# A ternary product that takes its layernorm afterwards: scale on the product, mean in the weights

### What does this kernel compute?

```python
def _layernorm(x, axis=-1, eps=1e-05):
    m = jnp.mean(x, axis=axis, keepdims=True)
    v = jnp.var(x, axis=axis, keepdims=True)
    return (x - m) / jnp.sqrt(v + eps)

# ternary ffn
def ste_quantize(w):
    scale = jnp.maximum(jnp.mean(jnp.abs(w)), EPS)
    return jnp.clip(jnp.round(w / scale), -1.0, 1.0)
w_ternary = ste_quantize(weight)
scale = jnp.maximum(jnp.mean(jnp.abs(weight)), EPS)
ffn = jnp.einsum('bsi,oi->bso', x, w_ternary * scale)

x = x + attention_over_heads(_layernorm(x))   # 3 products 256x256, small products per token, 2 products
x = x + ffn(_layernorm(x))                    # 1 product 256x256
x = x + bidirectional_mingru(_layernorm(x))   # 4 layers x 2 directions, 2 products and a scan each
x = x + gelu_mlp(_layernorm(x))               # 256 -> 1024 -> 256
```

### Which lines change?

The transpose takes x2 itself. During preparation the column means of the ternary weights are subtracted from them (an all-ones product on TensorE, a multiply-add on VectorE), so that the product of x2 with them is free of the row's mean; the row's scale is applied where the product is added to x2. The piece `n2` on ScalarE and two GpSimd operations a tile (mean times -1, that times the scale) go. All entries of `TIMES` are new.

```diff
     "pe": {
-        "A": {"t1": 2.272, "qk": 3.057, "v": 3.272, "t2": 13.295, "w1": 15.328, "w2": 17.282, "t3": 19.907,
-              "ffn": 21.13, "t4": 22.927},
+        "A": {"t1": 2.7683, "qk": 3.2569, "v": 3.377, "t2": 13.9388, "w1": 15.8001, "w2": 17.6532, "t3": 20.0381,
+              "ffn": 21.0679, "t4": 23.3413},
...
     "act": {
-              "g3": 12.74, "t2": 14.131, "w1": 16.212, "n2": 18.804, "t3": 20.178, "n3": 22.192, "t4": 22.462},
+              "g3": 13.1385, "t2": 14.234, "w1": 15.9718, "t3": 19.9739, "n3": 21.6925, "t4": 22.9101},
...
     "dve": {
-              "wr": (6.676, 7.347), "rmsa": 9.424, "at1": 10.317, "at": 11.189, "rmsc": 13.383, "x2": 17.696,
-              "bn2": 17.809, "mv2": 18.281, "x3": 20.612, "bn3": 21.088, "mv3": 21.177},
+              "wr": (6.489, 7.2564), "rmsa": 7.9884, "at1": 9.9635, "at": 11.1984, "rmsc": 13.0365, "x2": 17.4932,
+              "bn2": 17.76, "mv2": 18.265, "x3": 20.6206, "bn3": 20.6449, "mv3": 20.7084},
...
@@ -274,7 +278,6 @@
         b_st = sb("b_st", 2, 6)
         b_mv = sb("b_mv", 2, 2)
         b_rs = sb("b_rs", 2, 2)
-        n2 = sb("n2", D)
         n2T = sb("n2T", C, P)
         n3 = sb("n3", D)
         xm = sb("xm", NJ, D)
@@ -319,8 +322,8 @@
             ("r2", NJ, nc.gpsimd), ("at1", NJ, nc.vector), ("at", NJ, nc.vector), ("ms3", NJ, nc.scalar), ("r3a", NJ, nc.gpsimd), ("r3", NJ, nc.gpsimd), ("gf", NJ, nc.scalar),
             ("at2", NJ, nc.vector), ("xa", NJ, nc.gpsimd), ("t2", NJ, nc.tensor), ("e2", NJ, nc.scalar),
             ("w1", NJ, nc.tensor), ("gelu", NJ, nc.scalar), ("w2", NJ, nc.tensor), ("x2", NJ, nc.vector),
-            ("bn2", NJ, nc.vector), ("mv2", NJ, nc.vector), ("neg2", NJ, nc.gpsimd), ("rs2a", NJ, nc.gpsimd), ("rs2b", NJ, nc.gpsimd),
-            ("rs2", NJ, nc.gpsimd), ("n2", NJ, nc.scalar), ("t3", NJ, nc.tensor), ("e3", NJ, nc.scalar), ("ffn", NJ, nc.tensor),
+            ("bn2", NJ, nc.vector), ("mv2", NJ, nc.vector), ("rs2a", NJ, nc.gpsimd), ("rs2", NJ, nc.gpsimd),
+            ("t3", NJ, nc.tensor), ("e3", NJ, nc.scalar), ("ffn", NJ, nc.tensor),
             ("x3", NJ, nc.vector), ("bn3", NJ, nc.vector), ("mv3", NJ, nc.vector), ("neg3", NJ, nc.gpsimd), ("rs3a", NJ, nc.gpsimd),
             ("rs3b", NJ, nc.gpsimd), ("rs3", NJ, nc.gpsimd), ("n3", NJ, nc.scalar), ("t4", NJ, nc.tensor),
             ("e4", NJ, nc.scalar))}
@@ -346,7 +349,7 @@
         N_LD_A, N_LD_M, N_LD_F = 6, 2, 2
         prep = sem("prep")
         prep_act, prep_pe = sem("prep_act"), sem("prep_pe")
-        N_PREP = 17
+        N_PREP = 18
 
         x_v = x.rearrange("(s j p) f -> s p j f", p=P, j=NT)
         out_v = out.rearrange("(s j p) f -> s p j f", p=P, j=NT)
@@ -458,8 +461,8 @@
 
             def a_x2(s, j):
                 pool.wait_ge(A["mv2"].sem, A["mv2"].at(s, j))
-                pool.wait_ge(A["n2"].sem, A["n2"].at(s, j - 1))
-                affine_one(b_rs[:, 0], b_mv[:, 0], LN_ADD, A["neg2"], A["rs2a"], A["rs2b"], A["rs2"], s, j)
+                pool.wait_ge(A["x3"].sem, A["x3"].at(s, j - 1))
+                inv_sqrt(b_rs[:, 0, 0:1], b_mv[:, 0, 1:2], 1, LN_ADD, A["rs2a"], A["rs2"], s, j)
 
             def a_x3(s, j):
                 pool.wait_ge(A["mv3"].sem, A["mv3"].at(s, j))
@@ -562,12 +565,6 @@
                 nc.scalar.activation(g3f[:, :], g3_row, ACT.Copy, scale=r3[:, 1:2], bias=1.0)\
                     .then_inc(A["gf"].sem, 1)
 
-            def a_n2(s, j):
-                act.wait_ge(A["rs2"].sem, A["rs2"].at(s, j))
-                act.wait_ge(A["t3"].sem, A["t3"].at(s, j - 1))
-                nc.scalar.activation(n2[:, :], x2[:, j % 2], ACT.Identity, scale=b_rs[:, 0, 0:1],
-                                     bias=b_rs[:, 0, 1:2]).then_inc(A["n2"].sem, 1)
-
             def a_n3(s, j):
                 act.wait_ge(A["rs3"].sem, A["rs3"].at(s, j))
                 act.wait_ge(A["t4"].sem, A["t4"].at(s, j - 1))
@@ -662,7 +659,7 @@
                     .then_inc(Fv["hid"].sem, 1)
 
             run_all(act, "act", {"xn": a_xn, "t1": a_t1, "relu": a_relu, "v": a_v, "exp": a_exp, "sqa": a_sqa,
-                                 "sqb": a_sqb, "g3": a_g3, "t2": a_t2, "w1": a_w1, "n2": a_n2, "t3": a_t3,
+                                 "sqb": a_sqb, "g3": a_g3, "t2": a_t2, "w1": a_w1, "t3": a_t3,
                                  "n3": a_n3, "t4": a_t4, "z": m_tz, "h": m_th, "a": m_a, "norm": m_norm,
                                  "back": m_back, "f_n": f_n, "f_t": f_t, "f_g": f_g})
 
@@ -712,6 +709,12 @@
             step(nc.vector.tensor_scalar(above, w_flat, tern[:, 2:3], tern[:, 1:2], ALU.is_gt, ALU.mult))
             step(nc.vector.tensor_scalar(w_flat, w_flat, tern[:, 3:4], tern[:, 1:2], ALU.is_lt, ALU.mult))
             step(nc.vector.tensor_tensor(w_flat, above, w_flat, ALU.subtract))
+
+            dve.wait_ge(prep_pe, 2)
+            for c in range(C):
+                last = nc.vector.scalar_tensor_tensor(w12f[:, 2, c], pf[1][:, 0:D], -1.0 / D, w12f[:, 2, c],
+                                                      ALU.mult, ALU.add)
+            step(last)
             step(nc.vector.memset(tern[:, 0:1], 0.0))
             assert done[0] == N_PREP, done
 
@@ -825,7 +828,7 @@
                 dve.wait_ge(A["w2"].sem, A["w2"].at(s, j))
                 dve.wait_ge(A["xa"].sem, A["xa"].at(s, j))
                 dve.wait_ge(A["x3"].sem, A["x3"].at(s, j - 2))
-                dve.wait_ge(A["n2"].sem, A["n2"].at(s, j - 2))
+                dve.wait_ge(A["t3"].sem, A["t3"].at(s, j - 2))
                 nc.vector.tensor_tensor(x2[:, j % 2], xa[:, j], product["w2"], ALU.add).then_inc(A["x2"].sem, 1)
 
             def a_bn2(s, j):
@@ -842,7 +845,9 @@
                 dve.wait_ge(A["ffn"].sem, A["ffn"].at(s, j))
 
                 dve.wait_ge(M["keep"].sem, M["keep"].at(s + -1, j))
-                nc.vector.tensor_tensor(xm[:, j], x2[:, j % 2], product["ffn"], ALU.add).then_inc(A["x3"].sem, 1)
+                dve.wait_ge(A["rs2"].sem, A["rs2"].at(s, j))
+                nc.vector.scalar_tensor_tensor(xm[:, j], product["ffn"], b_rs[:, 0, 0:1], x2[:, j % 2], ALU.mult, ALU.add)\
+                    .then_inc(A["x3"].sem, 1)
 
             def a_bn3(s, j):
                 dve.wait_ge(A["x3"].sem, A["x3"].at(s, j))
@@ -933,6 +938,10 @@
 
             pe.wait_ge(prep, 3)
             nc.tensor.matmul(a1[:, 0:1], ones[:, :], tern[:, 0:1], start=True, stop=True).then_inc(prep_pe, 1)
+            pe.wait_ge(prep, 16)
+            for c in range(C):
+                last = nc.tensor.matmul(pf[1][:, 0:D], ones[:, :], w12f[:, 2, c], start=c == 0, stop=c == C - 1)
+            last.then_inc(prep_pe, 1)
 
             pe.wait_ge(prep, N_PREP)
 
@@ -1005,8 +1014,8 @@
                              [w12f[:, 1, c] for c in range(C)], A["w2"])
 
             def a_t3(s, j):
-                pe.wait_ge(A["n2"].sem, A["n2"].at(s, j))
-                transpose_tile("t3", n2, s, j, A["e3"])
+                pe.wait_ge(A["x2"].sem, A["x2"].at(s, j))
+                transpose_tile("t3", x2[:, j % 2], s, j, A["e3"])
 
             def a_ffn(s, j):
                 pe.wait_ge(A["e3"].sem, A["e3"].at(s, j))
```

More of the change, by code:

```diff
@@ new lines @@
+        "M": {"z": (0.4003, 1.3607), "h": (0.7473, 1.3798), "turn": (3.3452, 3.358), "back": (4.8049, 4.8159)},
+        "S": {"fuse": ((32.1435, 32.2486, 32.665, 32.6854), (52.4004, 52.4277, 52.5892, 52.6673)),
+              "f_t": ((36.3123, 37.2174), (54.6306, 55.1838)),
+              "f_g": ((37.5526, 38.1538, 40.3055, 41.1089, 42.2349, 42.4797, 44.0581, 45.1926), (55.7689, 56.7615,
+             56.9165, 57.4116, 59.1762, 59.6724, 60.8351, 61.7379)),
+              "f_o": ((46.7371, 47.0047, 48.4469, 48.973), (63.6737, 64.8605, 66.4583, 68.0024))},
@@ L120 @@
     },
     "act": {
[3 rows of a table removed]
[L125 to L129, removed]
[3 rows of a table added]
+              "norm": (3.7275, 3.8572, 3.8625, 3.9056), "back": (4.5125, 4.5159)},
+        "S": {"f_n": ((32.7619, 32.8974, 33.2689, 33.5264), (52.8646, 53.2536, 53.4246, 53.6197)),
+              "f_t": ((37.026, 37.2084), (54.2413, 54.6647)),
+              "f_g": ((37.7425, 37.9022, 40.4335, 41.4815, 42.1035, 43.6283, 44.5439, 45.4062), (55.9948, 56.5115,
+             58.2571, 58.8638, 59.611, 61.1184, 61.3454, 62.5555))},
@@ L130 @@
     },
     "dve": {
[3 rows of a table removed]
-        "M": {"nb": 1.532, "clip": 1.75, "scan": (2.006, 2.05), "stat": (2.688, 2.779, 3.046, 3.067), "mean": 3.103},
-        "S": {"ln1": (-37.454, -19.875), "x4": ((32.014, 32.423), (52.129, 52.292)), "f_ln": (32.538, 52.453),
-              "out": ((46.055, 47.166, 47.936, 48.405), (64.256, 65.355, 66.312, 67.951))},
[3 rows of a table added]
+        "M": {"nb": 1.4607, "clip": 1.6413, "scan": (1.7722, 1.8596), "stat": (2.6396, 2.6959, 2.7181, 2.8341),
+              "mean": 3.1165},
+        "S": {"ln1": (-37.6859, -19.9341), "x4": ((32.3297, 32.4586), (52.0403, 52.1717)),
+              "f_ln": (32.4771, 52.2128),
```

(9 more changed lines are left out.)

### Where does the old version spend its time?

The page is one execution under the profiler, slowest core; times in us unless marked ns, Lnnn a source line. Parts: engine busy times, 40 slices in busy tenths (PEclk is TensorE's granted clock), DMA queues, the critical chain, the costliest instruction groups (busy, mean ns, idle before and its releaser), DMA issues.

```text
span 4681.3 us, 67634 instructions
## 1 busy us (share of the span) xinstructions
PE 4394.0 (94%) x18178; PEld 2791.9 (60%) x18178; DVE 4270.6 (91%) x6809; ACT 3073.5 (66%) x5691; POOL 3103.6 (66%) x3620
## 2 busy tenths in 40 slices
PE   3678999999999999999999999999999999999998
PEld 1345656666665666666566665666666566666665
DVE  7999999999999999999999999999999999998442
ACT  2456677666677666767766676776666766666553
POOL 4767777676777677677776777777677776766210
PEclk7789999999999999999999999999999999999999
DMA  2000000000000000000000000000000000000000
GB/s 85 5 5 5 5 10 10 4 7 10 11 10 10 11 1 11 10 10 10 10 7 4 11 10 11 10 10 2 10 11 10 10 11 10 1 14 1 10 5 10
DMA packets 35685, 47.63 MB, mean 10 GB/s; under 512 B 1440, under 2 KB 34336, under 8 KB 34848
## 3 DMA queue, kind: packets, MB, share of 16 engines
q1 hardware_dynamic: 34368, 39.09, 2.6%
q10 hardware_dynamic: 864, 3.35, 0.2%
HBM read 25.66 MB, written 16.78 MB: 9 GB/s over the span
## 4 chain that ended last, share of the span: by engine, by line
PE 47%; DVE 34%; issue 16%; POOL 1%; ACT 1%; DVEq 0%; DMA 0%; ACTq 0%; POOLq 0%
PE ph L1035 9%; PE pz L1035 9%; PE pf L967 8%; DVE prod L783 7%; DVE gh L876 6%; PE tu L1054 6%; PE a L967 5%; DVE prod L755 4%; PE pf L1091 4%; DVE m_st L883 3%; DVE wv L791 3%; PE tu L967 3%; PE tu L1065 3%; DVE kv L767 2%; DVE ga L867 2%
## 5 line engine op out<-in xcount | busy, mean ns | idle before, releaser
L442 POOL TENSOR_TENSOR prod_g<-ve,qk 128x512 f32<-128x512 f32 x512 | 859.4, 1698 | 70.6 <-DVE qk L742 67.5
L411 POOL TENSOR_TENSOR m_rs<-m_mv,consts 128x4 f32<-128x4 f32 x256 | 69.1, 270 | 1031.7 <-DVE m_mv L891 1031.7
L876 DVE TENSOR_TENSOR_SCAN gh<-ga,gh 128x512 f32<-128x512 f32 x512 | 735.1, 1473 | 10.1 <-DVE ga L867 6.9
L1035 PE MATMUL pz<-hs,wgru 128*128 128x512 f32 x1536 | 724.5, 594 | 0.0
L1035 PE MATMUL ph<-hs,wgru 128*128 128x512 f32 x1536 | 723.2, 593 | 0.0
L407 POOL TENSOR_TENSOR r<-r,neg_half 128x16 f32<-128x16 f32 (+1 forms) x256 | 703.1, 2746 | 20.0
L611 ACT ACTIVATE ga<-pz,bz_half 128x512 f32<-128x512 f32 x512 | 352.9, 689 | 482.6 <-PE pz L1035 481.6
L633 ACT ACTIVATE mn<-tu,m_rs 128x256 f32<-128x256 f32 x1024 | 506.6, 563 | 176.1 <-POOL m_rs L415 176.0
L791 DVE TENSOR_REDUCE wv<-prod 128x128 f32<-128x2048 f32 x256 | 583.5, 2279 | 3.9
L783 DVE TENSOR_TENSOR prod<-qk,kv 128x2048 f32<-128x2048 f32 x256 | 584.6, 2284 | 0.4
L640 ACT ACTIVATE hs<-tu,cols 128x512 f32<-128x512 f32 x512 | 374.0, 785 | 211.9 <-PE tu L1065 211.6
(11 more groups left out here) (118 smaller groups left out, 8973.3 us busy)
## 6 DMA issues: line engine op xcount, KB each, us to landing
xa<-in_x SPq DMA_DIRECT2D x32, 512.0 KB, 4.1
out_x<-xf SPq DMA_DIRECT2D x32, 512.0 KB, 4.4
wgru<-in_wgru SPq DMA_DIRECT2D x1, 4096.0 KB, 24.1
ff<-in_ff ACTq DMA_DIRECT2D x2, 1024.0 KB, 12.4
wqkv<-in_wqkv SPq DMA_DIRECT2D x1, 768.0 KB, 7.9
w12f<-in_w12f ACTq DMA_DIRECT2D x1, 768.0 KB, 8.9
wfuse<-in_wfuse SPq DMA_DIRECT2D x1, 512.0 KB, 24.8
rows<-in_rows ACTq DMA_DIRECT2D x1, 392.0 KB, 3.4
```

The source lines that it names most:

```text
L442: nc.gpsimd.tensor_tensor(first_d[:, d], v_dh[:, d].unsqueeze(2).broadcast_to([P, 2, HD, H]), k_eh.unsqueeze(1).broadcast_to([P, 2, HD, H] ...
L876: nc.vector.tensor_tensor_scan(h_t, a_t, h_t, 0.0, ALU.mult, ALU.subtract)\
L1035: last = nc.tensor.matmul(zh[z][:, :], wgru[:, v, z, i, c * P:(c + 1) * P], src[:, i], start=i == 0, stop=i == C - 1)
```

### How fast was the old version?

| | before |
|---|---|
| time, median of 3 | 4684.45 us (4678.06 to 4685.61) |
| profiled execution | 4683.11 us, its span 4681.3 us |
| TensorE matmul busy | 4394.0 us (94%) |
| VectorE busy | 4270.6 us (91%) |
| ScalarE busy | 3073.5 us (66%) |
| GpSimd busy | 3103.6 us (66%) |
| mean granted clock | 0.98 |

### Faster or slower?

Faster: a run takes 1.3% less time than it did.

The changed kernel takes 4619.4 us (median of 4 runs, 4617.26 to 4620.68) against 4683.07 us (4678.06 to 4685.61): a ratio of 0.9865, 95% interval 0.9848 to 0.9882, or 64 us less. Its profiled execution has a span of 4615.4 us.

The account below looks back on a forecast made before the run. The prediction took TensorE to bound the loop, with VectorE close behind. From 4684 us it took 20 us of regained idle time and added 3 us of preparation: 4667 us, range 4620 to 4705 us.

Parts of the forecast that it names:

- TensorE bounds the loop: Loop: TensorE busy 1080.0 of 1104 us, idle 6.0 us a trip; over some 16 trips at most 96 us to regain.
- The removed norm and GpSimd operations lie off the path: Per tile, ScalarE's 600 ns norm and GpSimd's 709 ns multiply with a small one sit on engines with slack; no gain.
- VectorE's add costs the same as a multiply-add: VectorE in the loop: the add of 407 ns for 256 columns becomes a multiply-add of about the same 0.4 us.
- The product can stand earlier: Ternary product in the loop: shorter chain cuts VectorE's 4.7 us wait a trip; TensorE regains 1.3 us a trip, some 20 us.
- Preparation gains about 3 us: Before the loop: four short matmuls and two VectorE passes in series lengthen preparation by about 3 us.
- The relaid lists can put a piece ahead of its input just as well: Rival, loop order: 1.5 us more TensorE idle a trip, about 4711 us; chance 0.24 for slower by over 0.2%.

### Why was the prediction right or wrong?

The prediction forecast 4667 us, a gain of about 17 us; measured were 4619.4 us against 4683.07, a gain of 64 us. The direction was right, the size was off by more than a factor of three. A trip of the loop, below, is the work on one pair of sequences, eight tiles; the list of an engine is the order in which it takes its pieces, set by the table `TIMES`.

The main cause of the measured outcome is the new order of the lists, and in it the place of GpSimd's outer product against VectorE's scans. The new order with the old algebra took 4636.8 us; the new algebra in the old order took 4690.1 us, slower than before. In the kernel before, in six of the eight tiles of a trip, an outer-product instruction of GpSimd came to run between two scans of VectorE, and the pair of scans took some 3.6 to 3.8 us. In the changed kernel the shorter residual add comes between them in every tile, and the pair takes 2.83 us. VectorE's busy time fell from 266.1 to 261.2 us a trip with it, and the trip from 276.35 to 271.89 us. Adding one idle GpSimd instruction of 128x4 elements a tile to the kernel before, which delays the outer product past the scans and leaves every list and all other work as they were, took 4620.9 us: a gain as large as the whole, without the change. With one quarter of the outer product put ahead of the residual add the changed kernel took 4661.0 us, and a scan of each such pair 2.2 us again.

- *TensorE bounds the loop, with 6.0 us of idle time a trip, so 96 us is the most that any order gives back.* This held as a bound: the trip fell by 4.5 us. But the prediction then looked for the gain in TensorE's waits alone. VectorE, 96% busy, was read as an engine of fixed busy time just behind. Its busy time was not fixed: the mean scan took 0.31 us more than the shortest one (1501 against 1186 ns), 10 us a trip over 32 scans, lost beside GpSimd's instructions. With GpSimd's outer product cut to 128x16, VectorE's busy time fell by 8.5 us a trip and TensorE's idle time from 6.0 to 1.9. TensorE's waits for the scan, 17.0 us in eight trips, fell to 10.1 us in the changed kernel; that they came from the slow scans fits these numbers and was not shown by itself.
- *The removed norm and GpSimd operations lie off the path.* Right in the old order: without them and with the lists unchanged the time rose by 9 us. In the new order it missed: putting them back cost the changed kernel 17 us with the norm at a place chosen by hand, 1.1 us a trip of it as TensorE's wait for the norm.
- *VectorE's add costs the same as a multiply-add.* Nearly: 474 ns against 408, half a microsecond a trip.
- *The product can stand earlier, VectorE waits less for it, and that gives back about a fifth of TensorE's idle time, 1.3 us a trip, 20 us in all.* This is the step that failed, in size and in mechanism. The wait for the product did fall, from 37.3 to 13.4 us in eight trips, but other waits for TensorE took its place and VectorE's idle time went from 10.3 to 10.7 us a trip. The kernel before with the idle GpSimd instruction gained 62 us with that wait still at 38.0 us. What gave the time back was 4.9 us a trip of VectorE's busy time, which the prediction held constant. The sign that was there to be seen was in the profile of before: a scan of 128x512 with a mean of 1473 ns, while the shortest took 1.19 us and the longest 2.23, and the outer product at 1698 ns while single ones took 1.27.
- *Preparation gains about 3 us.* Right. The first statistics instruction of the loop's work began 6.60 us after the weights had landed before, and 9.60 us after.
- *The relaid lists can put a piece ahead of its input just as well, about 4711 us.* It did not happen, but the risk was real in another form: a single entry of GpSimd's list moved the changed kernel by 42 us.

The preparation in the timeline of VectorE, before:

```profile
11.00 0.16 DVE L683 TENSOR_TENSOR lam<-lam 128x2 f32<-128x2 f32 x1 [11.00 <-DMA w12f<-in_w12f]
...
17.60 1.48 DVE L730 BATCH_NORM_STATS2 a_st<-xa 128x6 f32<-128x256 f32 x4
```

and after, where the first line begins when the weights have landed, the second is the new subtraction of the column means, with its wait for TensorE's sum, and the third the first work of the loop:

```profile
10.88 0.16 DVE L680 TENSOR_TENSOR lam<-lam 128x2 f32<-128x2 f32 x1 [10.88 <-DMA w12f<-in_w12f]
...
19.56 0.76 DVE L715 SCALAR_TENSOR_TENSOR w12f<-pf,w12f 128x256 f32<-128x256 f32 x2 [2.24 <-PE pf L943]
...
20.48 1.40 DVE L733 BATCH_NORM_STATS2 a_st<-xa 128x6 f32<-128x256 f32 x4
```

What stays open: which entries of the new lists moved the residual add behind the start of the first scan; how the 17 us between the new order with the old algebra (4636.8 us) and the changed kernel divide between the norm's place in ScalarE's list and the work taken away. And with GpSimd's outer product cut to 128x16, the kernel before still takes 1.0 us a trip more than the changed one, 16 us in all from one run of each (4601.45 and 4585.05 us), that no run here assigns to a piece.

### What carries over to other kernels?

The busy time of an engine is not its work. When VectorE and GpSimd both work on SBUF, compare the mean of each costly instruction with its shortest, form by form; a gap may be time lost to the other engine (a timeline of both shows it), it counts as busy, and an order that moves the two apart can take it back without removing any work. Before an edit to the algebra is credited with a gain that came together with a new order, run each alone: here the algebra alone lost 9 us and the order alone gained 44.

### What did the runs show of the hardware?

- A scan of 128x512 takes 1.2 us alone. Issued while GpSimd ran an outer product of 128x512 (1.27 us alone) it took 2.21 to 2.23 us, and issued while GpSimd ran the residual add of 128x256 it took 1.63 to 1.68 us. The GpSimd instruction grows in the same way: the outer product to 2.18 us, the residual add from 0.81 to 1.41 us, a one-column add from 0.45 to 2.19 us when it began just behind the start of a VectorE product of 2.28 us.
- GpSimd's power does not hold up a scan. In the kernel before, the power of 128x16 elements ran from 2282.79 us for 3.40 us, and the two scans issued at 2283.67 us, inside it, took 2.33 us together (timeline of the kernel before):

```profile
2283.67 2.33 DVE L876 TENSOR_TENSOR_SCAN gh<-ga,gh 128x512 f32<-128x512 f32 x2
...
2282.79 3.40 POOL L407 TENSOR_TENSOR r<-r,neg_half 128x16 f32<-128x16 f32 x1
```

- In the same way, beside an added power of 128x4 elements, the pause, a scan took 1.19 us. So an added power made a kernel 62 us faster, as it kept the outer product off the scans. The Trainium skill, page "SBUF — State Buffer", section "SBUF: two separate sides", has the engine that starts first hold the shared pair for its whole instruction. The outer product and the scans behave so (2.18 us for an outer product issued during a scan, 2.21 us for the scan behind it); the power does not, and here the measurement decides.
